# Norms broadcast through DRAM, half-array products gathered in one block per pair, three banks for the miscellaneous products

### Which function is being tuned?

```python
y = affine(conv1x1(x, fc1_w, fc1_b), fc1_s, fc1_t)
nodes = windows of y                      # 1024 windows, 64 nodes, 96 channels
nrm = jnp.maximum(jnp.linalg.norm(nodes, axis=-1, keepdims=True), 1e-12)
xn = nodes / nrm
sq = jnp.sum(xn * xn, axis=-1, keepdims=True)
dist = sq - 2.0 * jnp.einsum('bnc,bmc->bnm', xn, xn) + sq.transpose(0, 2, 1)
_, idx = jax.lax.top_k(-dist, 9)
feat = jnp.concatenate([x_i, x_j - x_i], axis=-1)
h = jnp.einsum('bnkc,oc->bnko', feat, ew) + eb        # 192 outputs
h = jnp.max(jax.nn.gelu(h * es + et, approximate=False), axis=2)
x = affine(conv1x1(windows back to the image, fc2_w, fc2_b), fc2_s, fc2_t) + x

h = jax.nn.relu(_bn(jnp.einsum('oc,bchw->bohw', w1, x), g1, b1, m1, v1))     # 576 channels
h = depthwise 3 x 3 convolution of h with wd, padding 1
h = jax.nn.relu(_bn(h, gd, bd, md, vd))
out = x + _bn(jnp.einsum('oc,bchw->bohw', w2, h), g2, b2, m2, v2)
```

### What does the change do?

The inverse norms of half an image and the term -1/2 |xn|^2 are transposed by one product into 32 rows, stored to DRAM and read back broadcast to 97 partitions by two transfers of SyncE's queue, in place of, for each of the four chunks, four diagonal scalings on ScalarE, four products with a matrix of ones and a copy. The one-hots (`pone`) move into the bank of the values (`pvu`), and the bank left over becomes a third `pmisc`. The last product of a w2 job takes 128 rows, with weights that are zero in one half, in place of 64. Within a step, all miscellaneous jobs now come ahead of the self products, and values, third gather, half-array self products and the next scores stand in a row. ScalarE's order follows.

```diff
@@ -17,6 +17,7 @@
 STRIPS = H // STRIP
 SLOTS = PAIRS // STRIPS
 TAPS = 9
+MISC = 3
 PADW = W + 2
 ONE128 = 128
 NPAIRS, NSTRIPS = B * PAIRS, B * STRIPS
@@ -32,9 +33,9 @@
 FC1_AT = {1: 0, 2: 1, 4: 2, 5: 3}
 SSQ_AT = {2: 0, 3: 1, 5: 2, 6: 3}
 NORMS_AT = 7
-DIAG_AT = {8: 0, 10: 1, 11: 2, 12: 3}
-INV_AT = {9: 0, 11: 1, 12: 2, 13: 3}
-XN_AT = {10: 0, 12: 1, 13: 2, 14: 3}
+INV_AT = {8: 0}
+ROWS_AT = 9
+XN_AT = {11: 0, 12: 1, 13: 2, 14: 3}
 
 W1_AT = {-1: [(0, 0), (0, 1), (0, 2)], 0: [(1, 0), (1, 1)], 1: [(1, 2), (2, 0)],
          2: [(2, 1), (2, 2), (3, 0)], 3: [(3, 1), (3, 2), (4, 0)], 4: [(4, 1)]}
@@ -134,7 +135,19 @@
 
     if not isinstance(b, int):
         b = 1
-    return (jobs_before(b) + jobs_in(b, p) + k) % 2
+    return (jobs_in(b, p) + k) % MISC
+
+
+def bank_free(b, p, k):
+
+    if not isinstance(b, int):
+        b = 1
+    i = jobs_in(b, p) + k
+    if i >= MISC:
+        return MISC
+    n = jobs_in(b - 1) if b >= 0 else 0
+    earlier = [j for j in range(n) if j % MISC == i % MISC]
+    return i + n - earlier[-1] if earlier else i + 1
 
 
 def when(b, p, ago):
...
         ysq = sb("ysq", [C, 2, CW])
         ssq = sb("ssq", [128, 4 * PPC])
         clamped = sb("clamped", [128, 4 * PPC])
-        inv = sb("inv", [128, 4 * PPC])
-        sqn = sb("sqn", [128, 4 * PPC])
-        diag = sb("diag", [128, 2, PPC, 128])
-        invb = sb("invb", [C + 1, 2, CW])
+        sqn = sb("sqn", [128, 2, 4 * PPC])
+        norms = sb("norms", [128, 2, 4 * PPC])
+        norm_rows = sb("norm_rows", [8 * PPC, 128])
+        rows_dram = nc.dram_tensor("rows_dram", [2, 4 * CW], f32, kind="Internal").ap()
+        invb = sb("invb", [C + 1, 4, CW])
         top8 = sb("top8", [128, 2, 8])
         idx = sb("idx", [128, 2, 8], u32)
         feat = sb("feat", [128, 2, 128], f16)
@@ -234,11 +247,11 @@
         acc = sb("acc", [128, 2, 5, STRIP * W])
         res = sb("res", [C, 2, CW])
 
-        pmisc = [pb(f"pmisc{k}", [128, 512]) for k in range(2)]
+        pmisc = [pb(f"pmisc{k}", [128, 512]) for k in range(MISC)]
         pscore = pb("pscore", [128, 512])
         pself = pb("pself", [128, 512])
-        pone = pb("pone", [128, KN, NODES])
         pvu = pb("pvu", [128, 512])
+        pone = pvu[:, :].rearrange("p (k n) -> p k n", k=KN)
         pg = [pb(f"pg{k}", [128, 512]) for k in range(2)]
 
 
...
@@ -292,8 +305,27 @@
             sp.dma_start(c16f[:, :], consts16).then_inc(param_load, 16)
             load_half(0, 1)
 
+            def broadcast_norms(b, p, bi, h):
+
+                n = 2 * bi + h
+                fb, fp = when(b, p, ROWS_AT - 8)
+                sp.wait_ge(misc_evac, job_at(fb, fp, "inv", 4 * h))
+                sp.sem_inc(sp_passed, 1)
+                sp.dma_start(rows_dram.rearrange("k (r n) -> (k r) n", n=128), norm_rows[:, :]).then_inc(rows_stored, 16)
+                sp.wait_ge(rows_stored, 16 * (n + 1))
+                sp.sem_inc(sp_passed, 1)
+                if due(count := 4 * n):
+                    sp.wait_ge(xn_ready, count)
+                sp.sem_inc(sp_passed, 1)
+                rows = invb[:, :, :].rearrange("p c n -> p (c n)")
+                sp.dma_start(rows[0:C, :], rows_dram[0:1, :].to_broadcast([C, 4 * CW])).then_inc(rows_loaded, 16)
+                sp.dma_start(rows[C:C + 1, :], rows_dram[1:2, :]).then_inc(rows_loaded, 16)
+
             def image(b, p0, p1):
                 for p in range(p0, p1):
+                    h = 1 if p < 16 else 0
+                    if p % 16 == ROWS_AT and valid(b if h else b + 1, B):
+                        broadcast_norms(b, p, b if h else b + 1, h)
 
                     if p in (1, 8) and valid(b, B) and valid(b + 1, B):
                         h = p // 8
...
@@ -346,21 +378,21 @@
                 if due(count := job_at(fb, fp, "ssq", 4 * h + 3)):
                     pool.wait_ge(misc_evac, count)
 
-                if due(count := 4 * n):
-                    pool.wait_ge(diag_ready, count)
+                if due(count := 32 * n):
+                    pool.wait_ge(rows_loaded, count)
                 pool.sem_inc(pool_passed, 1)
+                inv = norms[:, 0, :]
                 nc.gpsimd.tensor_scalar(clamped[:, :], ssq[:, :], 1e-24, None, ALU.max).then_inc(pool_step, 1)
-                pool.wait_ge(pool_step, 3 * n + 1)
-                nc.gpsimd.tensor_tensor(inv[:, :], clamped[:, :], expo[:, 0:1].to_broadcast([128, 4 * PPC]),
+                pool.wait_ge(pool_step, 4 * n + 1)
+                nc.gpsimd.tensor_tensor(inv, clamped[:, :], expo[:, 0:1].to_broadcast([128, 4 * PPC]),
                                         ALU.pow).then_inc(pool_step, 1)
-                pool.wait_ge(pool_step, 3 * n + 2)
-                nc.gpsimd.tensor_tensor(sqn[:, :], ssq[:, :], inv[:, :], ALU.mult).then_inc(pool_step, 1)
-                pool.wait_ge(pool_step, 3 * n + 3)
-
-                if due(count := 4 * n):
-                    pool.wait_ge(xn_ready, count)
+                pool.wait_ge(pool_step, 4 * n + 2)
+                nc.gpsimd.tensor_tensor(sqn[:, 0, :], ssq[:, :], inv, ALU.mult).then_inc(pool_step, 1)
+                pool.wait_ge(pool_step, 4 * n + 3)
...
@@ -394,7 +426,7 @@
 
                 n = jobs_before(b) + jobs_in(b if isinstance(b, int) else 1, p) + k
 
-                if due(count := n - 1):
+                if due(count := n - bank_free(b, p, k) + 1):
                     pe.wait_ge(misc_evac, count)
                 ps = pmisc[bank_of(b, p, k)]
                 kind = job[0]
@@ -415,11 +447,9 @@
                 elif kind == "inv":
 
                     bi, c = job[1:]
-                    if due(count := CHUNKS * bi + c + 1):
-                        pe.wait_ge(diag_ready, count)
-                    for j in range(PPC):
-                        last = nc.tensor.matmul(ps[0:C + 1, j * 128:(j + 1) * 128], onesq[:, (c % 4) * PPC + j, :],
-                                                diag[:, c % 2, j, :], start=True, stop=True)
+                    pe.wait_ge(inv_ready, 2 * bi + c // 4 + 1)
+                    last = nc.tensor.matmul(ps[0:8 * PPC, 0:128], norms[:, :, :].rearrange("p k j -> p (k j)"),
+                                            eye128[:, :], start=True, stop=True)
                 elif kind == "fc2":
                     bc, c = job[1:]
                     if due(count := PAIRS * bc + PPC * (c + 1)):
@@ -462,10 +492,9 @@
                     for gr in range(FULL):
                         nc.tensor.matmul(ps[0:C, 0:4 * W], w2T[:, gr, :], acc[:, par, gr, q * 4 * W:(q + 1) * 4 * W],
                                          start=(gr == 0), stop=False)
-                    u = 64 * (q // 2)
-                    last = nc.tensor.matmul(ps[0:C, 0:4 * W], w2T[u:u + 64, FULL, :],
-                                     acc[u:u + 64, par, FULL, (q % 2) * 4 * W:(q % 2 + 1) * 4 * W],
-                                     start=False, stop=True)
+                    last = nc.tensor.matmul(ps[0:C, 0:4 * W], w2T[:, FULL + q // 2, :],
+                                            acc[:, par, FULL, (q % 2) * 4 * W:(q % 2 + 1) * 4 * W],
+                                            start=False, stop=True)
                 last.then_inc(misc_ready, 1)
 
...
@@ -506,7 +535,7 @@
                     pe.wait_ge(featT_evac, count)
 
                 if due(count := P):
-                    pe.wait_ge(onehot_ready, count)
+                    pe.wait_ge(vu_evac, count)
                 for k in range(KN):
                     last = nc.tensor.matmul(pone[:, k, :], LK[:, k, :], featT[:, p % 2, :], start=True, stop=True)
                 last.then_inc(onehot_in, 1)
@@ -515,8 +544,8 @@
 
                 c, o = pair(p)
 
-                if due(count := P):
-                    pe.wait_ge(vu_evac, count)
+                if due(count := P + 1):
+                    pe.wait_ge(onehot_ready, count)
                 for w in range(2):
                     nodes = y[:, c, o + NODES * w:o + NODES * (w + 1)]
                     for k in range(2):
@@ -542,13 +571,18 @@
                                                 start=True, stop=True)
                 last.then_inc(gather_ready, 1)
 
-            def gather_self(P, p):
+            def self_full(P, p):
                 r = p % 2
+                if due(count := P):
+                    pe.wait_ge(self_gelu, count)
 
                 pe.wait_ge(featT_evac, P + 3 if not isinstance(P, int) else min(P + 3, NPAIRS))
                 for w in range(2):
                     nc.tensor.matmul(pself[:, 64 * w:64 * w + 64], VU[:, r, w, 0:ONE128], MV[:, r, w, KN * NODES:],
                                      start=True, stop=True)
+
+            def self_half(P, p):
+                r = p % 2
                 for w in range(2):
                     last = nc.tensor.matmul(pself[64 * w:64 * w + 64, 128:192], VU[:, r, w, ONE128:O],
                                             MV[:, r, w, KN * NODES:], start=True, stop=True)
...
@@ -581,16 +615,16 @@
```

(84 more changed lines are left out.)

### What does the profiler show before the change?

How to read it: one execution, slowest core, us unless ns; L and a number is a source line. 1 busy time by engine, 2 the same in 40 slices (tenths; PEclk the granted TensorE clock), 3 DMA queues, 4 the chain that set the end, 5 groups by cost and what they waited for, 6 DMA issues and landing times.

```text
span 4540.9 us, 86354 instructions
## 1 busy us (share of the span) xinstructions
PE 4365.7 (96%) x27648; PEld 2450.1 (54%) x27648; DVE 4093.2 (90%) x5297; ACT 3820.6 (84%) x7749; POOL 497.0 (11%) x516
## 2 busy tenths in 40 slices
PE   5999999999999999999999999999999999999995
PEld 3555555555555555555555555555555555555552
DVE  3699999999899989999999899999999999999998
ACT  4888888888888888888888888888888888888883
POOL 0011101011111011111011010111110111110100
PEclk9999999999999999999999999999999999999996
DMA  1011110111111011011111101111110110100111
GB/s 38 16 21 27 19 31 17 26 27 24 24 22 31 17 29 24 17 35 18 25 25 19 33 17 24 29 24 24 22 31 17 29 24 17 36 17 17 22 18 25
DMA packets 47855, 108.74 MB, mean 24 GB/s; under 512 B 6722, under 2 KB 6978, under 8 KB 44292
## 3 DMA queue, kind: packets, MB, share of 16 engines
q0 software_dynamic: 28672, 50.35, 7.8%
q1 hardware_dynamic: 18692, 52.21, 4.3%
HBM read 52.20 MB, written 25.17 MB: 17 GB/s over the span
## 4 chain that ended last, share of the span: by engine, by line
PE 85%; ACT 7%; DVE 4%; issue 3%; SPq 0%; DMA 0%; ACTq 0%; POOL 0%; POOLq 0%; DVEq 0%
PE pg L538 21%; PE pmisc L447 10%; PE pmisc L463 10%; PE pg L541 8%; PE pvu L525 8%; PE pself L550 5%; DVE acc L932 3%; PE pmisc L466 3%; PE pmisc L421 3%; PE pone L511 3%; PE pself L553 3%; PE pmisc L406 3%; PE pmisc L430 2%; PE pmisc L432 2%; PE pmisc L413 2%
## 5 line engine op out<-in xcount | busy, mean ns | idle before, releaser
L932 DVE SCALAR_TENSOR_TENSOR acc<-hpad,w,acc 128x1024 f32<-128x1024 f32 (+1 forms) x2560 | 2919.8, 1173 | 165.9 <-ACT acc L740 165.9
L538 PE MATMUL pg<-MV,VU 128*128 128x512 f32 x2048 | 1150.1, 644 | 50.1 <-ACT VU L715 45.3
L724 ACT ACTIVATE g<-pg 128x512 f32<-128x512 f32 x1536 | 913.0, 594 | 99.6 <-PE pg L538 76.3
L919 DVE TENSOR_REDUCE hid<-g 128x192 f32<-128x1728 f32 x512 | 995.0, 1943 | 0.9 <-ACT g L730 0.8
L707 ACT ACTIVATE MV<-pone,cst 64x512 f32<-64x512 f32 x1024 | 696.2, 680 | 9.6 <-PE pone L511 0.3
L447 PE MATMUL pmisc<-x,w 96*128 96x384 f32 (+1 forms) x1536 | 651.5, 507 | 17.0 <-ACT hpad L654 16.9
L654 ACT ACTIVATE hpad<-pmisc,sh,sc 128x384 f32<-128x384 f32 (+1 forms) x768 | 507.7, 662 | 51.3 <-PE pmisc L447 23.6
L463 PE MATMUL pmisc<-acc,w 128*96 128x256 f32 x2048 | 508.1, 392 | 25.7 <-ACT acc L747 24.3
L541 PE MATMUL pg<-MV,VU 128*64 128x512 f32 x2048 | 529.7, 593 | 0.5 <-ACT g L724 0.5
L447 PEld LDWEIGHTS pmisc<-x,w 96*128 96x128 f32 x1536 | 266.8, 192 | 433.9 <-issue 307.9
L463 PEld LDWEIGHTS pmisc<-acc,w 128*96 128x96 f32 x2048 | 319.0, 164 | 282.1 <-issue 139.9
(11 more groups left out here) (96 smaller groups left out, 4740.2 us busy)
## 6 DMA issues: line engine op xcount, KB each, us to landing
xin<-in_x_dram SPq DMA_DIRECT2D x32, 768.0 KB, 5.4
x<-in_x_dram POOLq DMA_DIRECT2D x128, 192.0 KB, 3.5
res<-x POOLq DMA_DIRECT2D x128, 192.0 KB, 3.5
out_dram<-res SPq DMA_DIRECT2D x128, 192.0 KB, 2.1
g<-in_consts_dram SPq DMA_DIRECT2D x1, 640.0 KB
w<-in_p_dram SPq DMA_DIRECT2D x1, 570.5 KB
w<-in_p_dram SPq DMA_DIRECT2D x1, 259.2 KB
g<-in_rows_dram SPq DMA_DIRECT2D x1, 218.2 KB
```

Source lines behind the costliest of these rows:

```text
L538: last = nc.tensor.matmul(ps[:, :], VU[:, r, part, 0:ONE128], cols[part], start=True, stop=True)
L724: nc.scalar.activation(g[:, p % 2, part, :, 0:KN], pg[(3 * p + part) % 2][:, :].rearrange("p (n k) -> p n k", k=KN), ACT.Gelu).then_inc(ge ...
L919: nc.vector.tensor_reduce(hid[:, c % 2, j, :, :], g[:, r], op=ALU.max, axis=AX.X).then_inc(hid_ready, 1)
L932: nc.vector.scalar_tensor_tensor(out=dst, in0=src, scalar=wk, in1=dst, op0=ALU.mult, op1=ALU.add).then_inc(tap_done, 1)
```

### How fast was the old version?

| | before |
|---|---|
| median of three runs | 4538.57 us |
| the profiled execution, its time | 4542.57 us |
| its span | 4540.9 us |
| mean granted TensorE clock | 0.989 |
| TensorE busy | 4365.7 us (96%), 27648 matmuls |
| VectorE busy | 4093.2 us (90%) |
| ScalarE busy | 3820.6 us (84%) |
| GpSimd busy | 497.0 us (11%) |
| chain of waits that ended last | TensorE 85%, ScalarE 7%, VectorE 4%, issue 3% |

### Faster or slower?

The kernel now needs 3.8% less time.

The change takes the kernel from 4537.0 us to 4364.8 us (median of four runs, 4361.4 to 4370.3): a ratio of 0.9621, with a 95% interval of 0.9604 to 0.9638, or 172 us less. The forecast was 4355 us. One of the four executions of the kernel with the feature copy first took 10121 us, and its ratio leaves that one out (the others took 4317.1 to 4321.7 us).

What follows compares the result with a forecast made beforehand. TensorE was taken to set the pace until VectorE takes over. Terms of 136, 46 and 102 us made 284 us off 4538.6 us; with about 100 us given back, the forecast was 4355 us, between 4250 and 4470.

Steps and rivals of the forecast that it cites:

- What bounds the kernel: In the steady stretch TensorE sets the pace, busy 1783.5 of 1816 us; work taken off it shortens the run.
- The norms' term: On TensorE, products broadcasting the norms, 141.3 us in 128 jobs, shrink to 32 small ones, about 5 us: minus 136 us.
- the two transfers for each half image would be hidden: The DRAM transfers of the broadcast norms have some pairs of time and should be hidden; no size given.
- The w2 term: Last product of each w2 group, on 128 rows, costs 0.25 us against 0.34, on 512 instructions: minus 46 us.
- The boundary term: Two boundaries per pair with blocks of half-array products go on TensorE, 2 x 0.10 us x 512: minus 102 us.
- Where the gain goes back: About 100 us returned; if all gains came through, VectorE would be busy nearly 99% of the steady part.
- only for pairs with few jobs: Self products wait for the feature copy behind the miscellaneous jobs, giving a short TensorE wait in pairs with few jobs.
- strongest case for the other side: TensorE waits for ScalarE's one-hots, feature and value copies, 0.7 us in 512 pairs, 358 us: 4613 us; slower 0.08.
- The third bank only trims small waits: The third bank for the miscellaneous jobs was said to trim small waits only; no size given.

### Why was the prediction right, and where its reasons were wrong?

The forecast was 284 us of TensorE work less, about 100 us given back, 4355 us in all. The kernel takes 4364.8 us. The main cause of the gain is TensorE work that is no longer done. Busy time fell by 324.5 us, and 144 us of it came back as new idle time, which leaves the 180 us by which the profiled span is shorter. Run by run:

| put into the kernel before | time | against before | TensorE busy, against before |
|---|---|---|---|
| norms through DRAM alone | 4451.1 us | -89 us | -88.7 us |
| w2's last product on 128 rows alone | 4475.0 us | -65 us | -85.2 us |
| new order and banks, norms and w2 as before | 4555.2 us | +18 us | -136.9 us |
| new order alone, two job banks | 4818.0 us | +278 us | +34.6 us |
| the whole change | 4364.8 us | -172 us | -324.5 us |

The measured gain is thus in the main that of the norms and of w2, 154 of 172 us. Order and banks by themselves gain nothing. All three together are about 36 us better than -89 - 65 + 18 = -136 us; ScalarE's lighter load is a likely reason, but no run isolates it. Nor was a kernel with the new norms and w2 in the old order run, so what order and banks are worth beside the other two is known only as the difference, some 18 us.

**What bounds the kernel (right).** TensorE, 98% busy in the steady stretch, sets the pace: with the norms' products taken out alone the time fell by 89 us for 88.7 us of TensorE work.

**The norms' term, 136 us (too large).** It was taken from the summed durations of the group, 141.3 us before. Durations of matmuls in a stream contain the fill that overlaps the next one. In the steady loop a job at the full clock took 0.89 us on the mean from start to start and takes 0.34 us in the new form, 0.89 x 128 - 0.34 x 32 = 103 us, and alone it gained 89 us, at a slightly lower granted clock (0.986 in place of 0.989). That the two transfers for each half image would be hidden was right: VectorE waited for the broadcast rows once, at the start.

```profile
DVE xn L930 <- DMA invb<-rows_dram: 22.6, 1, 22.6
```

**The w2 term, 46 us (too small).** Only the last product was priced. The products before and behind it pay as well, which the forecast left out. With only this product put on 128 rows, the four full products of a job took 1.80 us in place of 1.90 us from start to start, the last one 0.43 us in place of 0.60 us: 0.27 us in each of 256 jobs, 69 us. The self products behind such a job went from 0.58 to 0.49 us in 182 places, some 19 us more. TensorE's busy time fell by 85.2 us; the kernel gained 65 us, and the rest became waits.

**The boundary term, 102 us (the mechanism right, but it was not a gain of the run).** The third gather took 0.96 us to the next start when a full-width product followed and takes 0.86 us when one on 64 columns does. With the order and the banks alone TensorE's busy time fell by 136.9 us, where the forecast had 102 us: from start to start some 52 us at the third gathers, 44 us at the half-array self products, and the rest in the main at the jobs. The forecast had read its price where a gather enters such a block (0.94 against 1.04 us), which in the kernel before is so in 83 of 512 pairs at the values; most of what was saved stands where a half-width product leaves it, at the third gather of every pair, at much the same 0.10 us. The Trainium skill, "TensorEngine Tiling (Array Packing)", section "Key Properties", has the rule that changing the tiling mode drains the array; the 0.96 us against 0.86 us agree with it. What the forecast missed is that the same order lines up all jobs ahead of the self products, and these behind ScalarE's one-hots and feature copy: the kernel with order and banks stood idle 147.6 us more and was 18 us slower.

**Where the gain goes back, "to VectorE, about 100 us" (the size near, the cause wrong).** VectorE is 94% busy over the run of the changed kernel and 96.6% in its steady stretch, which looks like a limit. With a ninth of the taps nearly left out VectorE's work fell by 271 us, to 88%, and the time by 9 us, in a single execution and no more than executions of the changed kernel differ by. The give-back is the wait of TensorE for ScalarE: 138.3 us in 200 places for the copy of the transposed features, from 0.3 us before. With that copy ahead of the one-hots the kernel took 4320.1 us, 45 us less, and this wait fell to 3.3 us; but 48.4 us more stood at the values and 39.5 us more at the value copy, and TensorE's idle time fell by 18 us in all. That ScalarE's work in these steps is what holds TensorE is what these waits say; no kernel with less work for ScalarE in the new order, all else equal, was run to show it. The forecast named this wait, but only for pairs with few jobs, and called it short. Of the 200 waits 141 stand right behind a w1 job and 44 right behind the second gather, where no job stands between. Its strongest case for the other side had 0.7 us in each of 512 pairs, 358 us; measured were 0.69 us in 200 places.

**"The third bank only trims small waits" (wrong).** This is the step that failed most. In the kernel before, w1 jobs waited 20.6 us in the whole run for the ScalarE copies that empty their banks, since the jobs stand apart there. In the new order they stand back to back, and ScalarE empties a bank only when one-hots, feature copy and gelu are through. With two banks in place of three the changed kernel took 4604.0 us, 239 us more; the new order alone, with two banks, took 4818.0 us. In both, TensorE waited for the copies of the w1 jobs, 1.88 us in one place of the loop, and its granted clock fell: 0.964 and 0.959 on the mean, against 0.99. In one such place, with the order alone, TensorE was busy 0.31 us of 2 us, and the granted clock then stood at 0.50, the level of 1.2 GHz, for some 6 us, in which a gather of 0.86 us took 1.71 us. With the order and three banks it is back at 0.989. Of the 239 us some 110 are waits and 134 busy time at the lower clock. The Trainium skill, "TensorE: Matmul & The Clock Gate", section "A second HAM failure mode: psum-queue depth-cycling", describes how short idle times between groups of matmuls, while banks are cycled, make the clock swing between its two levels; the granted clock of these runs agrees.

The total came out right by luck as well as by reckoning, since errors offset each other. In TensorE's busy time the norms were 47 us too much (136 against 88.7), w2 39 us too little (46 against 85.2) and the new order with its banks 35 us too little (102 against 136.9), 310.8 us in all for the three taken apart, and the whole change took 324.5 us off in place of 284. The give-back was 144 us in place of 100, from another engine than the one named. So 284 - 100 = 184 us stood in the forecast, and 324.5 - 144.3 = 180.2 us in the profile.

### What carries over to other kernels?

Size a term of a busy TensorE from start to start, with the products before and behind it, and not from summed durations. When jobs are moved together, count the banks that they need until the engine that empties them comes round: waits that are absent from the trace before say nothing about the new order. An engine at 94 to 97% busy is a suspect and not a verdict; the test is to take work from it and to see if the time moves.

### What was not expected of the hardware?

Short waits cost more than their length. With the order alone TensorE's waits were 420 us in all, 245 us more than before, and yet its busy time rose as well, by 34.6 us, although the order itself had saved 136.9 us of products where the clock held. The difference, 4400.3 - 4228.8 = 171.5 us for the same products, goes with a mean granted clock of 0.959 in place of 0.989: by the two means and spans the lower clock is an estimated 148 us of it (0.041 x 4820.0 - 0.011 x 4551.6). A pair of 64-row products costs around it as well as in it: 0.10 us on the eight full instructions ahead, 0.17 us to the end of its own two, and 0.09 us on the self products behind.
